# Attention's x transposed by VectorE and 16 transfers inside SBUF instead of by TensorE, with negated queries, in a gated cross-attention and feed-forward kernel

## The edit

In attention, TensorE no longer transposes x, and PSUM is not used for it. VectorE turns every 32x32 block of the normalised x in place (four instructions for a batch, in slot 0), and in slot 1 the sync queue issues 16 transfers from SBUF to SBUF, each of 512 pieces of 128 bytes, which put the blocks where they belong. In slot 2 ScalarE copies the high part from there and VectorE subtracts to get the low part in place, both over 128-row tiles; xT is now laid out tile by tile, and the matmuls read it with a strided view. The load of the x after next waits for the 16 transfers. VectorE's normalisation moves from slot 1 to slot 0, and its sums and statistics from slot 0 to slot 3 of the turn before. In slot 3, in the turns from the second to the last but one, the output tile comes before the queries on TensorE, and on VectorE before the sums. The softmax scale, negated, is folded into Wq and bq, so that a minimum of the scores serves as the exponential's bias directly, and the eight small multiplications by which VectorE made that bias for a batch are gone.

```diff
@@ -158,6 +158,13 @@
         rstd = sb(whole, "rstd", [P, NT])
 
         xT = [[sb(whole, f"xT{s}_{i}", [P, KT, N], F32R) for i in range(2)] for s in range(2)]
+
+        def by_tiles(part, kt):
+            return part[:, :, kt * P:(kt + 1) * P]
+
+        def tiles_of(row):
+            return row.rearrange("p (t n) -> p t n", t=NT)
+
         x_loaded = sem(whole, "x_loaded")
         stats_ready = sem(whole, "stats_ready")
         sums_ready = sem(whole, "sums_ready")
...
+                                     lambda p: by_tiles(xT[0][p], kt), kt == 0, kt == KT - 1)
                     mm.then_inc(proj_full, 1)
 
                 @block.scalar
                 def _(act):
-                    def weight_hi(parts, at):
+                    def weight_hi(parts, at, scale=1.0):
...
                     act.activation(tanh_g[:, :], g_raw[:, :], ACT.Tanh)
                     act.wait_ge(phase_step, 9)
@@ -574,11 +583,12 @@
...
                     for g in range(G):
                         keys_lo(0, (g,))
                         sums(dve, 1, (g,))
                     weight_lo(wvT, WV_AT)
-                    weight_lo(wqT, WQ_AT)
+                    for kt in range(KT):
+                        dve.wait_ge(t_hi, hi_number(WQ_AT + kt))
+                        dve.scalar_tensor_tensor(out=wqT[1][:, kt, :], in0=s_bank[(WQ_AT + kt) % 4][:, :], scalar=-SCALE,
+                                                 in1=wqT[0][:, kt, :].bitcast(F32), op0=ALU.mult,
+                                                 op1=ALU.subtract).then_inc(t_split, 1)
                     statistics(dve, 1)
                     dve.wait_ge(bv_loaded, 16)
                     for j in range(RT - 1):
...
@@ -712,6 +727,10 @@
             oT = [[sb(st, f"oT{s}_{i}", [P, G, N], F32R) for i in range(2)] for s in range(2)]
             bo_rows = sb(st, "bo_rows", [P, D])
 
+            blocks_turned = sem(st, "blocks_turned_a")
+            blocks_moved = [sem(st, f"blocks_moved{q}") for q in range(QUADS)]
+            x_hi_ready = sem(st, "x_hi_ready")
+            x_split = sem(st, "x_split")
             t_full = sem(st, "t_full_a")
             t_hi = sem(st, "t_hi_a")
             t_split = sem(st, "t_split_a")
...
@@ -766,16 +784,20 @@
 
                     s.chunks = range(NC) if g % 2 == 0 else range(NC, PC)
                     s.probs = {c: t.next() for c in s.chunks} if s.finish else None
-                    s.x = [t.next() for _ in range(2)] if g in (1, 2) and place != AFTER else None
+                    s.split_x = g == 2 and place != AFTER
+                    s.sums = g == 3 and place not in (LAST, AFTER)
                     s.queries = None
...
+                        s.output = (b - 1, g - 2, *m.next())
                     if s.score and not (place == LAST and g == G - 1):
                         s.queries = (*m.next(), h.next()[0])
                         queries_done = s.queries[0]
-                    if g >= 2 and place != FIRST:
+                    if g >= 2 and place != FIRST and not s.output_first:
                         s.output = (b - 1, g - 2, *m.next())
                     if g < 2 and place not in (FIRST, SECOND):
                         s.output = (b - 2, g + 2, *m.next())
@@ -800,6 +822,12 @@
                 turn(B - 1, 1, LAST)
                 turn(B, 0, AFTER)
 
+            def x_lo(eng, b, parity, tiles):
+                for tile in tiles:
+                    eng.wait_ge(x_hi_ready, NT * (b - 1) + tile + 1)
+                    eng.tensor_tensor(xT[parity][1][:, tile, :], xT[parity][1][:, tile, :].bitcast(F32),
+                                      xT[parity][0][:, tile, :].bitcast(F32), ALU.subtract).then_inc(x_split, 1)
+
             def scores_view(half):
                 return pair_bank[half][:, :, 0:GC].rearrange("p n (h m) -> p n h m", m=M)
 
@@ -810,6 +838,17 @@
                 def load_x(source):
                     sp.dma_start(x_in[:, :, :], source).then_inc(x_loaded, 16)
 
+                def move_blocks(b, parity):
+                    sp.wait_ge(scores_full, 2 * G * (b - 1) + 2)
+                    sp.wait_ge(blocks_turned, NT * b)
+                    for q in range(QUADS):
+                        for c in range(QUADS):
+                            sp.dma_start(xT[parity][1][c * BLOCK:(c + 1) * BLOCK, :, :].bitcast(F32)
+                                         .rearrange("p t (k a j) -> p (t k) a j", k=KT, a=QUADS)[:, :, q, :],
+                                         x_in[q * BLOCK:(q + 1) * BLOCK, :, :]
+                                         .rearrange("p t (k a j) -> p (t k) a j", k=KT, a=QUADS)[:, :, c, :])\
+                              .then_inc(blocks_moved[q], 16)
+
                 def load_residual(b, tile):
                     sp.dma_start(residual[tile][:, :], x_tiles[b, :, tile]).then_inc(residual_loaded[tile], 16)
 
@@ -824,6 +863,15 @@
                 def turn(b, parity, place):
                     for g, s in enumerate(slots_of(b, place)):
 
+                        if g == 1 and place != AFTER:
+                            move_blocks(b + 1, 1 - parity)
+                        if g == 2 and place != AFTER:
+                            for moved in blocks_moved:
+                                sp.wait_ge(moved, 16 * QUADS * (b + 1))
+                            if b + 2 >= B:
+                                load_x(x1_tiles[b + 2 - B])
+                            else:
+                                load_x(x_tiles[b + 2])
                         if g == 3 and place != FIRST:
                             reload_residual(b, 0)
                         if g < 3 and place not in (FIRST, SECOND):
@@ -832,12 +880,6 @@
 
                             sp.wait_ge(scores_full, 2 * G * b + 2 * g + 2)
                             load_keys(sp, b + 1, g, keys_loaded[g])
-                        if g == 2 and place != AFTER:
-                            sp.wait_ge(t_full, s.x[1][0])
-                            if isinstance(b, int) and b + 2 >= B:
-                                load_x(x1_tiles[b + 2 - B])
-                            else:
...
                             probabilities(2 * G * b + 2 * g + 1, g, 0)
-                        if g == 0 and place != AFTER:
-                            rstd_of(pool, b + 2)
                         if s.score:
                             probabilities(2 * G * b + 2 * g + 2, g, 1)
 
...
@@ -921,8 +953,8 @@
                     if not (isinstance(n, int) and n <= 2):
                         pe.wait_ge(m_split, n - 2)
                     for kt in range(KT):
-                        mm = matmul3(pe, m_bank[bank][:, :], lambda p: wqT[p][:, kt, g * P:(g + 1) * P],
-                                     lambda p: xT[parity][p][:, kt, :], kt == 0, kt == KT - 1)
+                        mm = matmul3(pe, tiles_of(m_bank[bank][:, :]), lambda p: wqT[p][:, kt, g * P:(g + 1) * P],
+                                     lambda p: by_tiles(xT[parity][p], kt), kt == 0, kt == KT - 1)
                     mm.then_inc(m_full, 1)
 
                 def scores(b, g, half, queries_done, first):
@@ -976,18 +1008,17 @@
                         if s.values_first:
                             value_product(*s.back, *s.values[:2], s.probs[s.chunks[-1]][0])
                             last_heads = s.values[0]
-                        if s.queries:
+                        if s.queries and not s.output_first:
                             if g == 3:
-                                pe.wait_ge(t_split, x_split)
+                                pe.wait_ge(x_split, NT * (b + 1))
                             queries(parity ^ (g == 3), (g + 1) % G, *s.queries[:2])
                         if s.output:
                             if g == 2:
                                 pe.wait_ge(m_split, last_heads)
                             block_output(parity ^ (g >= 2), s.output[1], *s.output[2:])
-                        if s.x:
-                            for i in range(2):
-                                transpose_x(2 * (g - 1) + i, *s.x[i], b + 1)
-                            x_split = s.x[1][0]
+                        if s.queries and s.output_first:
+                            pe.wait_ge(x_split, NT * (b + 1))
+                            queries(1 - parity, 0, *s.queries[:2])
                         if s.finish and place == AFTER:
                             for c in s.chunks[2:]:
                                 transpose_probs(*s.back, c, *s.probs[c])
@@ -1007,14 +1038,19 @@
                     act.wait_ge(t_full, n)
                     act.activation(dst, t_bank[bank][:, :], ACT.Copy).then_inc(t_hi, 1)
 
+                def x_hi(parity, tiles):
+                    for tile in tiles:
+                        act.activation(xT[parity][0][:, tile, :], xT[parity][1][:, tile, :].bitcast(F32),
+                                       ACT.Copy).then_inc(x_hi_ready, 1)
+
                 def exponentials(unit, half):
```

(96 more changed lines are left out.)

8 lines of the change are left out of this document (4 added, 4 removed).

## The computation

```python
def attn(x1, x2):
    q = x1 @ Wq.T + bq; k = x2 @ Wk.T + bk; v = x2 @ Wv.T + bv      # 16 heads of 32
    scores = einsum('bhnd,bhmd->bhnm', q, k) / sqrt(32)
    return merge_heads(softmax(scores) @ v) @ Wo.T + bo

def ffn(x):                                                         # 512 -> 2048 -> 512
    hidden = x @ W1 + b1
    imag = w_imag * sin(phases + hidden * 0.1)
    phase = cos(phases) * w_real + sin(phases) * w_imag
    return relu(hidden + phase * imag * 0.1) @ W2 + b2

x = x + tanh(g_xattn) * attn(layernorm(x), ctx)
x = x + tanh(g_ffn) * ffn(layernorm(x))
```

## Baseline

| what | us |
|---|---|
| time, median of 3 runs | 2216.41 (2214.98 to 2216.45) |
| the profiled execution's own time | 2215.73 |
| its span | 2213.9 |
| TensorE matmul busy | 2178.8 (98%) |
| weight load busy (beside the matmuls) | 1823.5 (82%) |
| VectorE busy | 1439.3 (65%) |
| ScalarE busy | 1209.8 (55%) |
| GpSimd busy | 402.3 (18%) |
| share of TensorE in the chain that ended last | 60% of the span |

### Profiler output for the unedited kernel

How to read it: one execution, slowest core, us unless ns; L and a number is a source line. 1 busy time by engine, 2 the same in 40 slices (tenths; PEclk the granted TensorE clock), 3 DMA queues, 4 the chain that set the end, 5 groups by cost and what they waited for, 6 DMA issues and landing times.

```text
span 2213.9 us, 29244 instructions
## 1 busy us (share of the span) xinstructions
PE 2178.8 (98%) x10385; PEld 1823.5 (82%) x10385; DVE 1439.3 (65%) x2596; ACT 1209.8 (55%) x3571; POOL 402.3 (18%) x331
## 2 busy tenths in 40 slices
PE   8989999999999999999999999999999999999999
PEld 6778888888888877888888888888888888888887
DVE  4566776677677658656656666566566666665654
ACT  3477777777777746444444454444544444544443
POOL 4033333333333321101101001011011010010110
PEclk9999999999999999999999999999999999999999
DMA  7513233323333244213123123122131231231210
GB/s 225 187 36 98 81 88 79 104 82 87 96 86 83 79 141 121 75 40 77 57 58 77 58 58 77 57 39 74 41 77 57 58 76 58 57 76 58 39 39 19
DMA packets 267310, 170.14 MB, mean 77 GB/s; under 512 B 189124, under 2 KB 203817, under 8 KB 267167
## 3 DMA queue, kind: packets, MB, share of 16 engines
q1 hardware_dynamic: 265775, 167.62, 28.3%
q0 software_dynamic: 960, 0.64, 0.2%
q10 hardware_dynamic: 432, 0.04, 0.0%
HBM read 108.86 MB, written 59.38 MB: 76 GB/s over the span
## 4 chain that ended last, share of the span: by engine, by line
PE 60%; DVE 1%; DMA 1%; ACT 1%; SPq 0%; issue 0%; ACTq 0%; DVEq 0%
PE pair_bank L56 30%; PE m_bank L56 30%; DVE w_split L1380 0%; DMA quad_scratch<-x_in 0%; DMA w_chunk<-in_L_ffn_W_dram 0%; DVE hidden L1414 0%; DVE turns L1410 0%; ACT relu L1340 0%; DVE sine L1407 0%; SPq L1214 0%; ACT hidden L1349 0%; ACT turns L1351 0%; DVE stats L173 0%; DVE relu L1397 0%; DVE x_in L198 0%; SPq L1219 0%
## 5 line engine op out<-in xcount | busy, mean ns | idle before, releaser
L56 PE MATMUL pair_bank<-w_split,relu 128*128 128x512 f32 x3072 | 738.4, 389 | 4.3 <-DVE relu L1397 3.6
L56 PE MATMUL m_bank<-xT,w_split 128*128 128x512 f32 x3024 | 726.3, 389 | 0.0
L56 PEld LDWEIGHTS pair_bank<-w_split,relu 128*128 128x128 f32 x3072 | 576.2, 188 | 126.2 <-issue 4.5
L56 PEld LDWEIGHTS m_bank<-xT,w_split 128*128 128x128 f32 x3024 | 567.5, 188 | 117.8
L1356 ACT ACTIVATE sine<-turns 128x512 f32<-128x512 f32 x256 | 161.8, 632 | 393.6 <-DVE turns L1410 393.6
L1016 ACT ACTIVATE exps<-pair_bank,exp_bias 128x77 f32<-128x77 f32 x1024 | 318.7, 367 | 62.0 <-DVE exp_bias L1066 61.9
L1340 ACT ACTIVATE relu<-hidden 128x512 fp32r<-128x512 f32 x256 | 161.9, 632 | 330.8 <-PE m_bank L56 230.5
L1397 DVE SCALAR_TENSOR_TENSOR relu<-hidden,relu 128x512 fp32r<-128x512 f32 x256 | 180.9, 707 | 201.9 <-ACT relu L1340 201.9
L1414 DVE SCALAR_TENSOR_TENSOR hidden<-sine,sine_gain,hidden 128x512 f32<-128x512 f32 x256 | 197.1, 770 | 169.9 <-ACT sine L1356 169.9
L1016 ACT ACTIVATION_READ_ACCUMULATOR exps<-pair_bank,exp_bias 128x1 f32 x1024 | 254.9, 249 | 0.0
L193 POOL TENSOR_TENSOR rstd<-var_eps,minus_half 128x4 f32<-128x4 f32 x32 | 38.2, 1195 | 1187.2 <-DVE var_eps L189 1187.2
(11 more groups left out here) (124 smaller groups left out, 1949.1 us busy)
## 6 DMA issues: line engine op xcount, KB each, us to landing
x_in<-in_x_dram SPq DMA_DIRECT2D x16, 1024.0 KB, 5.6
residual<-in_x_dram SPq DMA_DIRECT2D x64, 256.0 KB, 2.7
x_scratch<-residual SPq DMA_DIRECT2D x64, 256.0 KB, 2.0
x_in<-x_scratch SPq DMA_DIRECT2D x16, 1024.0 KB, 5.5
residual<-x_scratch SPq DMA_DIRECT2D x64, 256.0 KB, 3.5
out_dram<-residual SPq DMA_DIRECT2D x64, 256.0 KB, 2.1
quad_scratch<-x_in SPq DMA_DIRECT2D x60, 256.0 KB, 5.3
x_in<-quad_scratch SPq DMA_DIRECT2D x60, 256.0 KB, 4.7
```

Source lines behind the costliest of these rows:

```text
L56: mm = pe.matmul(out, stationary(s), moving(m), start=first and n == 0, stop=last and n == len(PASSES) - 1)
```

## Timing with the edit

Change in run time: -0.16%.

The changed kernel took 2212.48 us in the median (2209.0 to 2214.59), and the kernel before, on the same chip, 2215.2 us (2213.49 to 2218.51). The ratio is 0.9984, with a 95% interval of 0.9977 to 0.9992: 0.16% faster, where 1.2% had been forecast.

The account below looks back on a forecast made before the run. The prediction took TensorE to bound attention, so work leaving it comes off the time: 2216.4 - 31.7 + 5 = 2189.7, said as 2189 us, with a range from 2179 to 2207.

Parts of the forecast that it names:

- What the removal is worth: Attention, TensorE: eight transposes of x hold it 0.99 us; 256 leave, so 32 x 0.99 = 31.7 us saved.
- what is taken back: Attention: about 5 us returned, for later slot 3 exponentials, some turns holding TensorE a few tenths, and the first turn.
- VectorE's load: Attention, VectorE: block transposes add 2.8 us a batch; busy about 32 of 42 us, so its sum doesn't bound.
- The transfers: Attention, from slot 1: 16 transfers take about 10 us, ending some 5 us before ScalarE wants them; DMA has room.
- The strongest way to the other side: Attention, slot 2: transfers over 20 us make ScalarE wait, holding TensorE 3 us a batch; about 2232 us; slower 0.07.
- The first turn: Attention's first turn: short of TensorE work, turn, transfers and split queue behind weight loads; part of the 5 us returned.

## Review

### Why the prediction was wrong

**What the removal is worth: right in kind, a sixth too high.** The prediction took eight transposes as 0.99 us, the distance between two weight loads. On TensorE itself eight of them take 0.79 us to the start of the head values and make these 0.08 longer, 0.87 us. Between the starts of slots, the two slots that lost them got 0.85 and 0.84 us shorter, 1.69 us a turn. The prediction's 1.98 a turn is 0.29 too much, 4.6 us over 16 turns.

**The step that failed: what is taken back.** The forecast was 31.7 us saved and 5 us returned. Nearly all was returned, and most of it in one slot of every turn: slot 0, which had held no transposes of x, grew from 10.59 to 11.77 us, so that a turn went only from 43.20 to 42.75 us. The prediction said that the exponentials of slot 3 would start later and hold TensorE "for a few tenths" in "some turns". They hold it 0.68 us, in every turn from turn 2 on, and a second term beside it was not seen.

**The main cause, shown.** The gain goes back at TensorE's waits in slot 0, for two reasons of order.

- In slot 3 the output tile now stands ahead of the queries. ScalarE has its copy of the queries between the first and the second exponentials, so the second exponentials wait for queries that end 2.8 us later. Behind them, on other engines, stand both the probabilities that TensorE transposes third in slot 0 and the copies that free the PSUM bank for it. With this swap alone put into the kernel before, where x's path was untouched, slot 0 grew from 10.59 to 11.28 us and the kernel took 2225.3 instead of 2215.46 us: 9.8 us. In the changed kernel x's low parts delay the first exponentials as well, to the same moment, but they are not needed for it: with half of them moved away the first exponentials came 2.0 us earlier, but ScalarE waited 2.45 us for the queries, and slot 0 still lasted 11.74 us.
- In slot 0 two of VectorE's block transposes stand ahead of the queries' low part, for which TensorE's head values wait. With nothing but these two moved behind it, slot 0 fell from 11.77 to 11.37 us and the kernel took 2202.88 us, 9.6 us less than the changed kernel. In the traces 5.1 us of that come from turn 2 on (0.40 us in each of 14 turns, less a little in slot 1). Ahead of turn 1 are 4.3 us, of which a shorter wait for the queries' low part gives 1.0 to 1.5. The rest isn't shown to be the edit's: 1.5 us lie in a setup that it doesn't touch, and the stretch from the first scores to turn 1, 39.5 us with the edit and 42.3 in the changed kernel, took 39.3 with the block transposes in their old place and only x's transfers changed.

Of 31.7 us forecast as saved, 2.7 arrived. By the slots, the 29 between them are 4.6 us of the removal's size, 9.7 for the swap (0.69 us in 14 turns), 5.6 for the block transposes' place (0.40 in 14), and about 2 for what is left in slots 0 and 3 (0.09 and 0.06 a turn), not tested. The other 7 lie at both ends of attention, where TensorE came 4.9 us later to turn 1 and the end took 1.6 us longer, less what turn 1 gave back. At the end TensorE waits 0.87 us for a residual and 0.43 for probabilities, waits which the kernel before didn't have there; what makes them was not tested. The swap's price was measured in the kernel before, so this sum is close and not exact. What the negated queries gave was not tried alone.

**Why the swap is there, and why undoing it doesn't pay.** The low parts of x used to be made two in slot 1 and two in slot 2. Now the transfers are issued for 11.5 us from 2.7 us into slot 1 (196.80 in a slot that began at 194.11), and all four high and low parts fall at the turn from slot 2 to slot 3. With the queries put first again and x's parts squeezed into the end of slot 2, slot 0 fell to 10.77 us but slot 3 rose from 10.18 to 11.39 us, 2213.69 us in all. With half of the low parts made later the queries waited for them, 17.5 us in all, and it took 2227.11 us. So in the changed kernel the swap is not a loss that can be taken back alone: with the low parts early slot 3 loses 1.2 us, more than the 1.0 us that slot 0 wins. What stays open is whether a third order avoids both waits; none was tried beyond these.

**VectorE's load: the argument by busy time was true and of no use.** The prediction counted 32 of 42 us on VectorE and took the rest as room; a turn went from 43.20 to 42.75 us, not from 44 to 42, which changes little. It is busy 39 to 47 us of 60 in the steady stretches, and still stands between an operand and TensorE. With half of the low parts moved, putting its second inverse (one over the second exponentials' sums) ahead of the statistics of x made the kernel 34 us slower again (2261.17 after 2227.11 us), because the inverse waited for late exponentials and held what stood behind it: a wait of up to 2.2 us, 16 times.

**The transfers: harmless as forecast, but slower.** The prediction gave them 10 us, an end 5 us ahead of ScalarE's use, and room in DMA. They were issued for 11.5 us and landed 2.3 us after their issue, about 3 us ahead of ScalarE, which did not wait for them in the steady turns. With the same bytes moved in 4 transfers of whole rows instead of 16 of small pieces, which leaves x untransposed, the turns lasted 42.81 instead of 42.73 us. The Trainium skill, page "DMA: Bandwidth & Descriptors", asks in section "Specifications" for at least 512 bytes a transfer for full rate, and says in section "Why small descriptors are slow (HBM only)" that transfers from SBUF to SBUF don't suffer that penalty. No run here separates the size of the pieces from the number of transfers; the 4 whole-row ones held the queue for 3.2 us instead of 11.5, and off TensorE's path that gave no time. The strided reads of xT cost none either: the next group started 2.72 us behind slot 1's queries, 2.75 before. The strongest way to the other side, transfers that take over 20 us, did not happen.

**The first turn: right in direction, too small.** TensorE reached slot 0 of turn 1 4.9 us later, of a 5 us allowance for this and the steady turns together. Two waits make it, 4.6 us for the queries' low part, where it was 1.6 before, and 3.5 us for x; with the first two block transposes moved behind it the first of them was 3.15 us. Behind the second wait the granted clock was 0.50 between 135 and 141 us, the 1.2 GHz level, and twelve matmuls took 5.49 us instead of 2.92. The Trainium skill, page "TensorE: Matmul & The Clock Gate", section "Why this matters for your kernels", says that gaps between matmul bursts drop the clock; the trace agrees. Turn 1 then gave back 4.0 us, 2.9 of them since an old wait for the normalised x is gone.

### What to carry to other kernels

When work leaves an engine that never waits, look for which of its operands had the least to spare, and follow that one back through each engine's fixed order: room by busy time says nothing on it. A swap on one engine must be checked against what other engines have queued behind its result; here 2.8 us on a matmul group moved a whole block of exponentials that didn't need it. Test each part of such a change alone: with one edit to VectorE's order the kernel took 9.6 us less, and the 5.1 us of it that lie in the steady turns are nearly twice what the whole change had brought.

### What the runs showed of the hardware

Eight 128x128 float32 transposes on TensorE, each shown as 0.27 us, lengthened the stream of matmuls by 0.87 us, and two by 0.21: 0.11 us each. A transfer inside SBUF of 512 pieces of 128 bytes held the sync queue for 0.63 us and landed 2.3 us after its issue in the median. With 16 of them a turn the DMA share of attention's steady stretch rose from 0.32 to 0.48; the granted clock was 1.00 before and after, and the output's twelve matmuls took 2.95 instead of 2.91 us.
